# A routed expert stage in five groups of sequences instead of four, with three pairs of DRAM buffers and two jobs moved to ScalarE

### What is the reference?

```
h = concat(emb_2[id2], emb_3[id3], emb_4[id4]) @ proj_w.T + proj_b      # (32, 512, 128)
n = layernorm(h)
h = h + (((n@q_w) @ (n@k_w).T * decay_weights) @ (n@v_w)) @ o_w.T * out_scale
n = layernorm(h); scores = n @ w_gate.T                                 # 64 experts
w, e = top_k(scores, 6); w = softmax(w)
routed = sum_k w[k] * ((silu(n @ w1[e_k].T) * (n @ w3[e_k].T)) @ w2[e_k])   # inner width 64
shared = (silu(n @ w_sg.T) * (n @ w_su.T)) @ w_sd.T                     # inner width 256
out = h + routed + shared
```

### What does the change do?

The groups become 4, 8, 8, 8 and 4 sequences (272 quads by the same rounding). A round takes 6 quads when it fetches nothing, 11 when it fetches, and 5 from round 34 on; before it was 9, and 12 from round 34 on. By `rounds()` there are again 52 rounds, quads from round 7 to 45, and fetches in rounds 14 to 17 and 24 to 51. The DRAM buffers for sorted rows and for results become three each, and the clearing of the second and third runs in rounds 1 to 4, two 4 MB pieces a round (before: five 3.5 MB pieces in rounds 3 to 7). From the third group on, a group may start one round sooner after its last sequence. ScalarE instead of VectorE copies the transposed rows out of PSUM, and ScalarE's queue instead of SyncE's issues the stores of the results.

```diff
--- before.py
+++ after.py
@@ -30,7 +30,7 @@
 
 
 
-GROUPS = (8, 9, 9, 6)
+GROUPS = (4, 8, 8, 8, 4)
 FIRST = [sum(GROUPS[:g]) for g in range(len(GROUPS))]
 GROUP_OF = [g for g, n in enumerate(GROUPS) for _ in range(n)]
 LAST_OF = [FIRST[g] + GROUPS[g] - 1 for g in range(len(GROUPS))]
@@ -45,10 +45,17 @@
 SLOTS = 8
 XN_RING, RANK_RING, RES_RING, ACC_RING, YG_RING = 4, 2, 2, 4, 8
 X_RING, W_RING, Y_RING = 3, 4, 4
-PER_ROUND, PER_ROUND_LATE = 9, 12
 LAYOUTS = 2
-ZERO_BLOCKS, ZERO_COLS = 56, 2 * QUAD * P
+BUFS = 3
+ZERO_BLOCKS, ZERO_COLS = 64, 2 * QUAD * P
 ZERO_PIECES = MAX_BLOCKS // ZERO_BLOCKS
+
+
+def quads_in(t, fetches):
+
+    if t >= SEQS + 2:
+        return 5
+    return 11 if fetches else 6
 
 
 def rounds():
@@ -59,17 +66,17 @@
     t = 0
     while next_c < SEQS:
         d = [t - 2] if 0 <= t - 2 < SEQS else []
+        c = []
+        if next_c < SEQS and done_q[-1] >= QUAD0[GROUP_OF[next_c] + 1]:
+            c = [next_c]
         q = []
         got = next_c
-        while len(q) < (PER_ROUND if t < SEQS + 2 else PER_ROUND_LATE) and next_q < QUAD0[-1]:
+        while len(q) < quads_in(t, bool(c)) and next_q < QUAD0[-1]:
             g = max(k for k in range(len(GROUPS)) if QUAD0[k] <= next_q)
-            if t < LAST_OF[g] + 4 or (g >= 2 and got <= LAST_OF[g - 2]):
+            if t < LAST_OF[g] + (4 if g < 2 else 3) or (g >= BUFS and got <= LAST_OF[g - BUFS]):
                 break
             q.append(next_q)
             next_q += 1
-        c = []
-        if next_c < SEQS and done_q[-1] >= QUAD0[GROUP_OF[next_c] + 1]:
-            c = [next_c]
         done_q.append(next_q)
         next_c += len(c)
         dispatch.append(d)
@@ -236,7 +243,7 @@
         s_av_ps = sem("s_av_ps")
         s_av = sem("s_av")
         s_zero = sem("s_zero")
-        s_zeroed = [sem(f"s_zeroed{par}") for par in range(2)]
+        s_zeroed = [sem(f"s_zeroed{par}") for par in range(BUFS)]
 
         s_gath = [[sem(f"s_gath{par}{n}") for n in range(NGRAMS)] for par in range(2)]
         s_emb_ps = sem("s_emb_ps")
@@ -385,7 +392,7 @@
                     sent_all(sp, g)
                 if q >= X_RING:
                     sp.wait_ge(s_xc_ps, q - X_RING + 1)
-                src = x_dram[g % 2][n * QUAD * P:(n + 1) * QUAD * P, :].rearrange("(j p) d -> p j d", p=P)
+                src = x_dram[g % BUFS][n * QUAD * P:(n + 1) * QUAD * P, :].rearrange("(j p) d -> p j d", p=P)
                 sp.dma_start(x_rows[:, q % X_RING, :, :], src).then_inc(s_x_load[q % X_RING], 16)
                 if n == 0:
                     sp.wait_ge(s_owner_row[g % LAYOUTS], 16 * (g // LAYOUTS + 1))
@@ -397,15 +404,6 @@
                 for j, e in enumerate(owners):
                     sp.dma_start(w_exp[:, q % W_RING, j, :], experts[bass.ds(e, 1), :, :].rearrange("e p n -> p (e n)")
                                  ).then_inc(s_w_load[q % W_RING], 16)
-
-            def store_quad(q):
-                g = group_of_quad(q)
-                n = q - QUAD0[g]
-                if n == 0 and g >= 2:
-                    combined_all(g - 2, sp)
-                sp.wait_ge(s_y, 2 * (q + 1))
-                dst = y_dram[g % 2][n * QUAD * P:(n + 1) * QUAD * P, :].rearrange("(j p) d -> p j d", p=P)
-                sp.dma_start(dst, y_rows[:, q % Y_RING, :, :]).then_inc(s_y_store[q % Y_RING], 16)
 
             loaded = 0
             for t in range(ROUNDS):
@@ -419,8 +417,6 @@
                         if q is not None and q + 2 == loaded and q + 2 <= here[-1]:
                             load_quad(q + 2)
                             loaded = q + 3
-                        if y is not None:
-                            store_quad(y)
                     if slot == 0:
                         for g in range(len(GROUPS)):
                             if t == LAST_OF[g] + 2:
@@ -431,8 +427,10 @@
                         s = t - 2
                         sp.wait_ge(s_res, s + 1)
                         sp.dma_start(out[s, :, :, :], res[:, s % RES_RING, :, :]).then_inc(s_spill[s % RES_RING], 16)
-                    if slot == 4 and 0 <= t - 3 < ZERO_PIECES:
-                        clear(1, t - 3)
+                    if slot in (4, 6) and 0 <= t - 1 < (BUFS - 1) * ZERO_PIECES // 2:
+
+                        n = 2 * (t - 1) + slot // 6
+                        clear(1 + n // ZERO_PIECES, n % ZERO_PIECES)
                     if slot == 3:
                         for s in combine[t]:
                             sp.wait_ge(s_spill[s % RES_RING], 16 * (s // RES_RING + 1))
@@ -477,14 +475,14 @@
 
             def send(s):
                 g = GROUP_OF[s]
-                if s == FIRST[g] and g >= 2:
-                    loads_of_x(g - 2, pool)
-                if s == FIRST[g] and g < 2:
+                if s == FIRST[g] and g >= BUFS:
+                    loads_of_x(g - BUFS, pool)
+                if s == FIRST[g] and g < BUFS:
                     pool.wait_ge(s_zeroed[g], 16 * ZERO_PIECES)
                 pool.wait_ge(s_idx, s + 1)
                 for c in range(CHUNKS):
                     for k in range(TOP_K):
-                        pool.indirect_dma_start(x_dram[g % 2], bass.IndirectOffsetOnAxis(ap=idx[:, s, c, k:k + 1], axis=0),
+                        pool.indirect_dma_start(x_dram[g % BUFS], bass.IndirectOffsetOnAxis(ap=idx[:, s, c, k:k + 1], axis=0),
                                                 xn2[:, s % XN_RING, c, :], None).then_inc(s_sent[s % XN_RING], 16)
 
             def fetch(s, c):
@@ -495,7 +493,7 @@
                 if r >= YG_RING:
                     pool.wait_ge(s_sum_chunk, r - YG_RING + 1)
                 for k in range(TOP_K):
-                    pool.indirect_dma_start(y_got[:, r % YG_RING, k, :], None, y_dram[g % 2][0:QUADS[g] * QUAD * P, :],
+                    pool.indirect_dma_start(y_got[:, r % YG_RING, k, :], None, y_dram[g % BUFS][0:QUADS[g] * QUAD * P, :],
                                             bass.IndirectOffsetOnAxis(ap=idx[:, s, c, k:k + 1], axis=0)
                                             ).then_inc(s_y_got[r % YG_RING], 16)
 
@@ -527,6 +525,10 @@
                 act.wait_ge(s_emb_ps, NGRAMS * s + n + 1)
                 act.activation(emb_t[:, n, first:end], ps[:, first:end], ACT.Copy).then_inc(s_emb_act, 1)
 
+            def turned(q):
+                act.wait_ge(s_xc_ps, q + 1)
+                act.activation(x_cols[:, q % 2, :], ps_x[:, :], ACT.Copy).then_inc(s_xc, 1)
+
             def up_gate(q):
                 act.wait_ge(s_up_ps, q + 1)
                 act.activation(gated[:, :], ps_u[:, 0:PAIRS * P], ACT.Silu).then_inc(s_gated, 1)
@@ -536,11 +538,18 @@
                 if q >= Y_RING:
                     act.wait_ge(s_y_store[q % Y_RING], 16 * (q // Y_RING))
                 elif q == 0:
-                    act.wait_ge(s_zeroed[0], 16 * ZERO_PIECES)
-                    act.wait_ge(s_zeroed[1], 16 * ZERO_PIECES)
+                    for par in range(BUFS):
+                        act.wait_ge(s_zeroed[par], 16 * ZERO_PIECES)
                 for h in range(2):
                     act.activation(y_rows[:, q % Y_RING, h::2, :],
                                    ps_y[h][:, 0:PAIRS * P].rearrange("p (a d) -> p a d", a=PAIRS), ACT.Copy).then_inc(s_y, 1)
+                g = group_of_quad(q)
+                n = q - QUAD0[g]
+                if n == 0 and g >= BUFS:
+                    combined_all(g - BUFS, act)
+                act.wait_ge(s_y, 2 * (q + 1))
+                dst = y_dram[g % BUFS][n * QUAD * P:(n + 1) * QUAD * P, :].rearrange("(j p) d -> p j d", p=P)
+                act.dma_start(dst, y_rows[:, q % Y_RING, :, :]).then_inc(s_y_store[q % Y_RING], 16)
 
             act.wait_ge(s_ident, 3)
             for t in range(ROUNDS):
@@ -576,6 +585,8 @@
                             act.wait_ge(s_shift, b + 1)
                             act.activation(expo[:, :, :], expo[:, :, :], ACT.Exp).then_inc(s_exp, 1)
                     for q, u, y in slot_ticks(t, slot):
+                        if q is not None:
+                            turned(q)
                         if u is not None:
                             up_gate(u)
                         if y is not None:
@@ -856,10 +867,6 @@
                     dve.drain()
                     dve.sem_inc(s_sum, 1)
 
-            def turned(q):
-                dve.wait_ge(s_xc_ps, q + 1)
-                dve.tensor_copy(x_cols[:, q % 2, :], ps_x[:, :]).then_inc(s_xc, 1)
-
             def raised(q):
                 dve.wait_ge(s_gated, q + 1)
                 dve.tensor_tensor(hid[:, q % 2, :], gated[:, :], ps_u[:, PAIRS * P:2 * PAIRS * P], ALU.mult).then_inc(s_hid, 1)
@@ -883,8 +890,6 @@
                     if slot == SLOTS - 1 and 0 <= b < SEQS:
                         lay_out(b)
                     for q, u, y in slot_ticks(t, slot):
-                        if q is not None:
-                            turned(q)
                         if u is not None:
                             raised(u)
 
```

(4 more changed lines are left out.)

### What does the profiler show before the change?

One profiled execution on the slowest core, in us unless ns is written; L12 is line 12 of the kernel. 1 busy time (PEld: TensorE's weight loads), 2 busy tenths in 40 slices (PEclk: granted clock), 3 DMA queues, 4 the chain that ended last, 5 costly groups with the idle time before them and its releaser, 6 DMA issues.

```text
span 2683.6 us, 41470 instructions
## 1 busy us (share of the span) xinstructions
PE 1446.5 (54%) x10929; PEld 1134.3 (42%) x10929; DVE 1534.8 (57%) x6520; ACT 533.0 (20%) x1154; POOL 1852.9 (69%) x1940
## 2 busy tenths in 40 slices
PE   4555555677777757655665564556546565630000
PEld 3443444465665535544444453445435444430000
DVE  5666667676666777766556675567533433353222
ACT  1111111222233312222221221122211121210000
POOL 6377777776556677777777777777777373367776
PEclk8777777788888878788777786888776777775555
DMA  6343412477677546666666653666778798872222
GB/s 246 126 156 127 153 56 74 125 223 212 196 208 219 146 114 173 203 182 197 190 177 182 186 146 111 185 198 190 228 232 254 227 260 235 233 209 76 68 69 63
DMA packets 541260, 460.03 MB, mean 171 GB/s; under 512 B 58081, under 2 KB 501218, under 8 KB 541026
## 3 DMA queue, kind: packets, MB, share of 16 engines
q1 hardware_dynamic: 479586, 331.43, 41.5%
q0 software_dynamic: 61440, 125.95, 16.6%
HBM read 286.23 MB, written 170.92 MB: 170 GB/s over the span
## 4 chain that ended last, share of the span: by engine, by line
POOL 38%; PE 18%; issue 16%; DVE 14%; SPq 6%; DMA 5%; DVEq 3%; ACT 1%; POOLq 0%
POOL y_got L498 19%; POOL x_dram L487 14%; POOL gath L474 5%; DMA x_rows<-x_dram 5%; PE ps_u L1033 3%; PE ps_b L936 3%; SPq L398 3%; PE ps_x L898 2%; SPq L394 2%; PE ps_e L999 2%; PE ps_y L1043 1%; DVE xn L686 1%; PE ps_a L961 1%; PE ps_b L946 1%; DVE stats L664 1%
## 5 line engine op out<-in xcount | busy, mean ns | idle before, releaser
L487 POOL DMA_INDIRECT x_dram<-xn,idx x768 | 751.7, 979 | 339.2 <-issue 232.0
L498 POOL DMA_INDIRECT y_got<-y_dram,idx x768 | 727.6, 947 | 357.6 <-issue 229.2
L852 DVE SCALAR_TENSOR_TENSOR acc<-y_got,weight,acc 128x128 f32<-128x128 f32 x768 | 270.3, 352 | 403.4 <-DMA y_got<-y_dram,idx 344.7
L898 PE MATMUL ps_x<-ident,x_rows 128*128 128x128 f32 x1024 | 206.6, 337 | 535.8 <-DVE x_cols L861 301.2
L474 POOL DMA_INDIRECT gath<-emb,ids x384 | 367.4, 957 | 118.2 <-issue 116.6
L898 PEld LDWEIGHTS ps_x<-ident,x_rows 128*128 128x128 f32 x1024 | 144.0, 172 | 613.9 <-issue 349.0
L1033 PE MATMUL ps_u<-x_cols,w_exp 128*64 128x128 f32 x4096 | 370.6, 338 | 0.1
L1033 PEld LDWEIGHTS ps_u<-x_cols,w_exp 128*64 128x64 f32 x4096 | 292.3, 171 | 58.5 <-issue 58.2
L532 ACT ACTIVATE gated<-ps_u 128x256 f32<-128x256 f32 x256 | 98.4, 384 | 995.9 <-PE ps_u L1033 965.7
L861 DVE COPY x_cols<-ps_x 128x512 f32<-128x512 f32 x256 | 175.7, 686 | 192.4 <-PE ps_x L898 188.1
L1043 PE MATMUL ps_y<-w_exp,hid 64*128 64x128 f32 x2048 | 222.2, 345 | 8.4 <-DVE hid L865 7.6
(11 more groups left out here) (165 smaller groups left out, 2177.4 us busy)
## 6 DMA issues: line engine op xcount, KB each, us to landing
w_exp<-experts SPq DMA_DIRECT2D x1024, 128.0 KB
x_rows<-x_dram SPq DMA_DIRECT2D x256, 256.0 KB
y_dram<-y_rows SPq DMA_DIRECT2D x256, 256.0 KB
x_dram<-y_rows SPq DMA_DIRECT2D x10, 3584.0 KB, 13.5
x_dram<-xn,idx POOLq DMA_INDIRECT x768
y_got<-y_dram,idx POOLq DMA_INDIRECT x768
out<-res SPq DMA_DIRECT2D x32, 256.0 KB
acc<-out SPq DMA_DIRECT2D x32, 256.0 KB, 4.3
```

The lines of the kernel that those rows point to most:

```text
L487: pool.indirect_dma_start(x_dram[g % 2], bass.IndirectOffsetOnAxis(ap=idx[:, s, c, k:k + 1], axis=0), xn2[:, s % XN_RING, c, :], None).the ...
L498: pool.indirect_dma_start(y_got[:, r % YG_RING, k, :], None, y_dram[g % 2][0:QUADS[g] * QUAD * P, :], bass.IndirectOffsetOnAxis(ap=idx[:, ...
L852: last = dve.scalar_tensor_tensor(out=part, in0=y_got[:, r % YG_RING, k, :], scalar=weight[:, s, c, k:k + 1], in1=part, op0=ALU.mult, op1= ...
L898: last = pe.transpose(chunk(dst, c), part, ident[:, :])
```

### How long did it take before?

| what | before |
|---|---|
| time, median of 3 | 2687.18 us (2680.39 to 2690.85) |
| profiled execution | 2685.33 us, span 2683.6 us |
| GpSimd (POOL) busy | 1852.9 us, 69% |
| VectorE (DVE) busy | 1534.8 us, 57% |
| TensorE (PE) busy | 1446.5 us, 54% |
| ScalarE (ACT) busy | 533.0 us, 20% |
| indirect transfers issued by POOL | 768 scatters (mean 979 ns), 768 fetches (947 ns), 384 gathers (957 ns) |
| DMA | 460.03 MB, mean 171 GB/s |

### What was expected?

The prediction took GpSimd's issuing of indirect transfers as the bound; of its 236 us of waits, 33.6 us at the start and about 60 us allowed would stay, so 2687 - 142 = 2545 us, range 2490 to 2635 us.

### What happened to the run time?

Faster: a run takes 6.5% less time than it did.

The changed kernel takes 2511.67 us (median of 4, 2510.68 to 2513.14) against 2687.45 us for the kernel before in the same comparison: ratio 0.935, 95% interval 0.933 to 0.9369, that is 176 us less.

The account below looks back on a forecast made before the run.

Parts of the forecast that it names:

- GpSimd as the bound, by its rate of 80 instructions in 100 us: In windows at 1400 and 2400 us GpSimd issues 80 or 81 instructions, about 1.25 us each; 1,920 transfers alone about 2,400 us.
- Rounds of 6 and 5 quads come down to GpSimd's own time: Rounds without a fetch come down to 36 x 1.25 = 45 us, late rounds to 24 x 1.25 = 30 us.
- the prediction's sum: GpSimd's waits of 236 us less 94 us that stay: 142 us go, from 2687 to 2545 us.
- 11 quads fit below a fetching round's 75 us: In rounds of 60 transfers 11 quads fit below 75 us; the window at 700 us ran 638 matmuls beside 60 transfers.
- The feared other side: 11 quads a round, 16 more quads and late fetches saturate DMA engines: fetching rounds 80 to 85 us, time near 2720 us.
- The allowance of about 60 us: About 60 us left for the first fetch, late rounds close to the DMA limit (0.85 busy) and denser clearing.
- The start wait: One GpSimd wait of 33.6 us at the start of the kernel stays.
- The copy on ScalarE lies mostly off GpSimd's path: The copy on ScalarE, 30% busy, shortens PE's waits of 301.2 us, which mostly lie off GpSimd's path.

### Why was the prediction right, and which terms were off?

The main cause: GpSimd issues 1,920 indirect transfers at about 1.25 us each, some 2,430 us of busy time and gaps, and the change took away three quarters of the time in which it waited between them. Its waits for row numbers, for additions and for stored results fell from 235.6 us to 58.9 us, by 176.7 us; the time fell by 176 us, from 2687 to 2512 us. The number of quads (batches of four blocks of expert work) in each round is the part that the gain rests on: with the old 9 and 12 quads a round put back into the changed kernel these waits were 174 us and the time 2624.7 us, 113 us more, while undoing the moves to ScalarE cost 4 us and the old groups 16 us. The new numbers with none of the other parts were not run, so how much they would win by themselves is open.

- **GpSimd as the bound, by its rate of 80 instructions in 100 us: right.** The prediction read 76 us busy in 100 us as full. Leaving out 128 fetches, in one run of the changed kernel, took 163 us off; 128 x 1.25 = 160 us. The Trainium skill, "DMA: Bandwidth & Descriptors", section "Latency and other measured facts", gives about 1 us to the first byte of a GpSimd transfer and puts it down to emitting the transfer; GpSimd's busy time for one here, 0.95 to 0.98 us, is of that size, and a gap of 0.3 us comes on top.
- **Rounds of 6 and 5 quads come down to GpSimd's own time: nearly so and wholly so.** Beside 5 quads it issues 80 in 100 us. Beside 6 it issues 72 in the window at 500 us, and 57.7 - 34.0 = 23.7 us of waits for row numbers remain before 700 us, which the prediction's sum had put at nothing; in the later rounds of 6 quads it issues 79 and does not wait. Why the first ones fall short was not tested.
- **11 quads fit below a fetching round's 75 us: right.** GpSimd shows 75.92 us in 100 us there, with 0.81 of the DMA time busy. The feared other side, DMA engines saturated and rounds of 80 to 85 us, did not come.
- **The allowance of about 60 us for the first fetch, for late rounds near the DMA limit and for denser clearing: far too large, and the step that put the forecast at 2545 instead of 2512 us.** What it was meant for measured about 1 us: 0.3 us before a group's first fetch, 0.9 us for additions in late rounds, and next to nothing for the clearing. The 23.7 us above, which the sum had left out, made up for part of the error, and that was luck. The start wait, forecast at 33.6 us, was 34.0 us. With the measured 25 us in place of 60 the sum would have been 2687 - (236 - 34 - 25) = 2510 us. The error was to read 0.85 busy DMA engines beside a waiting GpSimd as near a limit: with one fetch in six left out GpSimd kept its rate while they were 97% busy.
- **The denser clearing cost GpSimd next to nothing.** The windows around it, before and then changed, show 25.71 and 25.22 us of GpSimd's work (the column before the clock), then 50.86 and 51.03 us, at more than twice the GB/s at first. Before:

```profile
67.00:134.00 67.00, 36.75 (x167) 27.33 (x167) 42.70 (x201) 13.08 (x19) 25.71 (x27) 0.75 0.33 125
134.00:201.00 67.00, 35.47 (x188) 29.23 (x189) 46.44 (x250) 12.04 (x17) 50.86 (x53) 0.74 0.47 157
```

Changed:

```profile
67.00:134.00 67.00, 37.85 (x171) 28.38 (x170) 41.38 (x196) 13.07 (x19) 25.22 (x26) 0.75 0.89 345
134.00:201.00 67.00, 36.45 (x182) 30.09 (x183) 46.57 (x252) 12.04 (x17) 51.03 (x53) 0.71 0.79 293
```

- **The copy on ScalarE lies mostly off GpSimd's path: right for this change, wrong as a general statement.** With copy and stores both put back the changed kernel takes 2515.7 us, 4 us more; given alone to the kernel before they bring 2602.7 us, 84 us less, of which the stores are 55 us (2631.7 us). The reading that fits both: where a round of 9 or 12 quads is longer than GpSimd's share, what shortens a quad shortens GpSimd's wait; once the round has no more quads than GpSimd has time for, it hardly matters.
- **The groups:** with 8, 9, 9 and 6 sequences and all the rest of the change the time is 2527.6 us. The regrouping is worth 16 us here, although it saves two rounds; it also adds 16 quads. The third pair of buffers was not tried alone.

### What carries over to other kernels?

Where one engine's fixed number of instructions sets the time, split its span into busy time, gaps and waits: only the waits can be won without fewer instructions, and their rows name the rounds that cause them. Any engine's span splits this way, so first show that it is the limit, as here by its rate, the same beside 11 quads as beside none, and by leaving some of its instructions out. Give each round as much of the other work as fits beside the bounding engine's share of that round, so more where it has 60 transfers and less where it has 24, and not an equal amount. Two remedies for the same wait do not add: the moves were worth 84 us alone and 4 us beside the new number of quads, so each is to be measured on the kernel that it will stay in.

### What was not expected of the hardware?

- Issuing stores from a second queue brought 55 us. The Trainium skill, "DMA: Bandwidth & Descriptors", section "Issuing engines are not separate DMA queues", says that transfers started on several engines share the same 16 DMA engines and that this saves only the sequencer's time to start them, usually a small one. The trace agrees that this time counts, but here it was not small: with 12 quads a round SyncE's queue did little else than issue, with 16.5 us of waits in 200 us, and without the stores it issued the loads of 45 quads in the same time instead of 37, at 282 GB/s against 235 in the same late window. That this queue also stood 246 us in front of stores whose data ScalarE had not written yet explains less: only 10 us of it lie in those 200 us.
- The DMA engines took more than the 257 GB/s of the busiest late window before: 283 GB/s at 0.97 busy in rounds of 5 quads with a sixth of the fetches left out, and 382 GB/s in the slice in which the buffers are cleared.
- GpSimd's time for a fetch hardly moves with that load: 947 ns on average before, 949 ns in the changed kernel, and 950 ns with one fetch in six left out. In that kernel GpSimd issues 80 or 81 fetches in 100 us while the DMA engines are 97% busy, as many as the changed kernel at the end, where they are 27% busy.
